# A routed-attention and adapter kernel: feed-forward part joined to the attention block, adapter weights split early, b2 added on VectorE, last head summed in two partial sums a tile

## The edit

The second block is gone: each engine goes from the attention code straight into its own `feed_forward_...` function, and only semaphores order the two parts. TensorE begins the transposes once `out_done` says that the last banks are read, and takes each group of four tiles as soon as `out_merged` covers it. The tensors of the feed-forward part are laid over those of the heads. The adapter's weights are split after output tile 2. Two of the four `up_b` additions of GpSimd come after the last `z_lo`. `b2` is added by VectorE in four steps of 128x1024. Head 7 has two partial sums: ScalarE begins two terms, both of the first half tile, VectorE adds six, GpSimd merges two.

```diff
-        PARTS = 3
+        PARTS = 2
-        BEGUN = [[(0, 0), (1, 1)], [(0, 2)]]
-        ADDED = [[(2, 0), (3, 1)], [(2, 0), (3, 1), (1, 2)]]
+        OUT_BEGUN = [(0, 0), (1, 1)]
+        OUT_ADDED = [[(2, 0), (3, 1)], [(0, 0), (1, 1), (2, 0), (3, 1)]]
...
-        with nc.Block() as block:
-            @block.sync
-            ...
+        def feed_forward_sp(sp, one):
+            sp.wait_ge(ctx_done, GB * B)
...
         def feed_forward_pool(pool):
+            pool.wait_ge(out_merged, NT)
+            pool.wait_ge(upb_in, 16 * B)
+            for g in range(GB):
+                add_up_bias(g)
             ... mask ...
+            pool.wait_ge(z_lo_done, NG)
+            for g in range(GB, NG):
+                add_up_bias(g)
             pool.wait_ge(lnb_in, 16 * B)
-            add_b(0)
-            for g in range(NG):
-                rows = slice(g * GT, (g + 1) * GT)
-                nc.gpsimd.tensor_tensor(acc[:, rows, :], acc[:, rows, :],
-                                        b2_row[:, :].unsqueeze(1).to_broadcast([P, GT, D]),
-                                        ALU.add).then_inc(resid_done, 1)
-            add_b(1)
+            for b in range(B):
+                add_b(b)
...
         def feed_forward_pe(pe):
             def inputs(g):
+                pe.wait_ge(out_merged, (g + 1) * GT)
...
+            pe.wait_ge(out_done, 2 * NT)
...
         # ScalarE, head 7's outputs
+                for n in range(1, NT):
+                    output(n)
+                    if n == 2:
+                        act.wait_ge(down_in, 16 * B)
+                        nc.scalar.activation(down_hi[:], down_raw, ACT.Copy).then_inc(wsplit_hi, 1)
+                        act.wait_ge(up_in, 16 * B)
+                        nc.scalar.activation(up_hi[:], up_raw, ACT.Copy).then_inc(wsplit_hi, 1)
+                feed_forward_act(act)
...
         # VectorE, head 7's outputs
                 for i in range(1, 2 * NT):
                     output(i)
+                    if i == 5:
+                        dve.wait_ge(wsplit_hi, 1)
+                        nc.vector.tensor_tensor(down_lo[:], down_raw, f32(down_hi[:]), ALU.subtract).then_inc(
+                            wsplit_lo, 1)
+                        dve.wait_ge(wsplit_hi, 2)
+                        nc.vector.tensor_tensor(up_lo[:], up_raw, f32(up_hi[:]), ALU.subtract).then_inc(wsplit_lo, 1)
+                feed_forward_dve(dve)
...
         def feed_forward_dve(dve):
+            def residual(g):
+                rows = slice(g * GT, (g + 1) * GT)
+                dve.wait_ge(x_ready, XU)
+                dve.wait_ge(accup_done, NG)
+                nc.vector.tensor_tensor(acc[:, rows, :], acc[:, rows, :],
+                                        b2_row[:, :].unsqueeze(1).to_broadcast([P, GT, D]),
+                                        ALU.add).then_inc(resid_done, 1)
             tokens("x", 0, x_hi, x_lo)
             tokens("x", 1, x_hi, x_lo)
-            split_down()
             tokens("x", 2, x_hi, x_lo)
             tokens("x", 3, x_hi, x_lo)
-            split_up()
...
             statistics(3)
+            residual(0)
+            residual(1)
             normalise(2)
             normalise(3)
             block_diagonal(1)
             output(0)
             hidden(1)
+            residual(2)
+            residual(3)
             tokens("n", 2, n_hi, n_lo)
```

More of the change, by code:

```diff
@@ L103, in build @@
         lng_in = sem("lng_in")
+        tail = ExitStack()
+        LORA = HID // D
+        WU = DC * HID // BANK
+        KD = BANK // D
+        UPT = BANK // D
+        UB = TB // UPT
+        XU = NG * DC
+        W1U = DC * HID // BANK
+        WTU = W1U + HT * D // BANK
+        down_hi = sb(tail, "down_hi", [P, B, DC, P], F32R)
+        down_lo = sb(tail, "down_lo", [P, B, DC, P], F32R)
+        up_hi = sb(tail, "up_hi", [P, B, D], F32R)
+        up_lo = sb(tail, "up_lo", [P, B, D], F32R)
@@ new lines, in build @@
+        w1e_lo = sb(tail, "w1e_lo", [P, DC, HID], F32R)
+        w2e_hi = sb(tail, "w2e_hi", [P, HT, D], F32R)
+        w2e_lo = sb(tail, "w2e_lo", [P, HT, D], F32R)
+        w2_raw = sb(tail, "w2_raw", [P, DC, HID])
+        w_sum = sb(tail, "w_sum", [P, WU, BANK])
+        w1_raw = flat3(w_sum).rearrange("p (t d) -> p t d", d=D)
+        GR = 2
+        g32 = sb(tail, "g32", [P, GR, BANK])
+        g_hi = sb(tail, "g_hi", [P, HT, BANK], F32R)
+        g_lo = sb(tail, "g_lo", [P, HT, BANK], F32R)
@@ new lines, in build @@
+        z, z_hi, z_lo = flat3(w1T).rearrange("p (g n) -> p g n", g=NG), g_hi, g_lo
+        assert DC * HID == NG * BANK and NG <= HT
+        ff_banks = [ps(tail, f"bank{i}", [P, BANK]) for i in range(8)]
+        tail.close()
+        downb_in = sem("downb_in")
+        lnb_in = sem("lnb_in")
+        w1_in = sem("w1_in")
+        w2_in = sem("w2_in")
+        ffnb_in = sem("ffnb_in")
+        tok_in = sem("tok_in")
+        stored = sem("stored")
+        wsplit_hi = sem("wsplit_hi")
+        wsplit_lo = sem("wsplit_lo")
@@ new lines, in build @@
+        x_ready = sem("x_ready")
+        x_hi = sem("x_hi")
+        x_lo = sem("x_lo")
+        z_ready = sem("z_ready")
+        z_f32 = sem("z_f32")
+        z_hi_done = sem("z_hi_done")
+        z_lo_done = sem("z_lo_done")
+        accup_done = sem("accup_done")
+        resid_done = sem("resid_done")
+        up_ready = sem("up_ready")
+        up_added = sem("up_added")
+        stat_done = sem("stat_done")
+        var_done = sem("var_done")
+        rstd_done = sem("rstd_done")
+        std_done = sem("std_done")
@@ new lines, in build @@
+        unit_done = sem("unit_done")
+        scaled_done = sem("scaled_done")
+        normed_done = sem("normed_done")
+        wt_ready = sem("wt_ready")
+        wt_done = sem("wt_done")
+        n_ready = sem("n_ready")
+        n_hi = sem("n_hi")
+        n_lo = sem("n_lo")
+        mask_one = sem("mask_one")
+        mask_done = sem("mask_done")
+        bd_done = sem("bd_done")
+        m_ready = sem("m_ready")
+        m_sum = sem("m_sum")
+        m_hi = sem("m_hi")
+        m_lo = sem("m_lo")
@@ new lines, in build @@
+        f1_ready = sem("f1_ready")
+        gelu_done = sem("gelu_done")
+        ghi_done = sem("ghi_done")
+        glo_done = sem("glo_done")
+        f2_ready = sem("f2_ready")
+        f2_done = sem("f2_done")
+        order = [("x", g) for g in range(NG)] + [("z", g) for g in range(NG)]
+        order += [("up", b) for b in range(B)] + [("wt", 0), ("n", 0), ("m1", 0), ("m2", 0), ("f1", 0), ("n", 1)]
+        order += [("f2", 0), ("f1", 1), ("n", 2), ("n", 3), ("m1", 1), ("f2", 1), ("m2", 1)]
@@ new lines, in build, with ff_bank @@
+        order += [("f1", 2), ("f2", 2), ("f1", 3), ("f2", 3)]
+        assert NG == 4 and B == 2
+        per = {"x": DC, "z": 1, "up": UB, "wt": WTU, "n": DC, "m1": WU, "m2": WU, "f1": HT, "f2": GT}
+        uses = [(kind, i, j) for kind, i in order for j in range(per[kind])]
+        reader = {"x": x_lo, "z": z_hi_done, "up": up_added, "wt": wt_done, "n": n_lo, "m1": m_sum, "m2": m_sum,
+                  "f1": ghi_done, "f2": f2_done}
+        def ff_bank(kind, i, j):
+            return ff_banks[uses.index((kind, i, j)) % 8]
@@ new lines, in feed_forward_act, with tokens, down, weights @@
+        def feed_forward_act(act):
+            def tokens(kind, g, ready, done):
+                for c in range(DC):
+                    act.wait_ge(ready, g * DC + c + 1)
+                    nc.scalar.activation(tokT_hi[:, c, g * BANK:(g + 1) * BANK], ff_bank(kind, g, c)[:, :],
+                                         ACT.Copy).then_inc(done, 1)
+            def down(g):
+                act.wait_ge(z_ready, g + 1)
+                bias = down_b[:, g // GB:g // GB + 1]
+                src = ff_bank("z", g, 0)[:, :]
+                nc.scalar.activation(z[:, g, :], src, ACT.Relu, bias=bias).then_inc(z_f32, 1)
+                nc.scalar.activation(z_hi[:, g, :], src, ACT.Relu, bias=bias).then_inc(z_hi_done, 1)
+            def weights():
+                act.wait_ge(z_lo_done, NG)
+                for n in range(WTU):
+                    act.wait_ge(wt_ready, n + 1)
+                    if n < W1U:
+                        c, q = divmod(n, HT // GT)
+                        dst = w1T[:, c, q * BANK:(q + 1) * BANK]
+                    else:
+                        dst = w2T[:, (n - W1U) * KD:(n - W1U + 1) * KD, :].rearrange("p t d -> p (t d)")
+                    nc.scalar.activation(dst, ff_bank("wt", 0, n)[:, :], ACT.Copy).then_inc(wt_done, 1)
+            def deviations(g):
+                rows = slice(g * GT, (g + 1) * GT)
+                act.wait_ge(var_done, g + 1)
+                nc.scalar.activation(std[:, rows], var_eps[:, rows], ACT.Sqrt).then_inc(std_done, 1)
+            def modulate(b, part):
+                for n in range(WU):
+                    act.wait_ge(m_sum, (2 * b + part) * WU + n + 1)
+                    if part == 0:
```

(193 more changed lines are left out.)

666 lines of the change are left out of this document (180 added, 486 removed).

## The program it belongs to

```python
# x: [2, 1024, 256] f32; attention with 8 heads, 8 experts a head for values and outputs, 2 chosen per token
gate_v, gate_o = sel_gate(y, sel_v_w), sel_gate(y, sel_o_w)      # y = cond(x)
v   = einsum('bshep,bshe->bhsp', einsum('bsd,hedp->bshep', y, v_w), gate_v)
att = softmax(einsum('bhqp,bhkp->bhqk', q, k) * SCALE)
ctx = einsum('bhqk,bhkp->bqhp', att, v)
x   = x + einsum('bshep,hepd->bsd', ctx[:, :, :, None] * gate_o[..., None], o_w)
# adapter and layer norm on the new x, with the weights of one profile per batch row
z = relu(x @ down_w + down_b);  y = x + z @ up_w + up_b;  n = layernorm(y) * ln_g + ln_b
# feed-forward; m1 and m2 are outer products of tokens 1 to 16 of n
h   = gelu(n @ W1.T + scale * (n @ m1.T) + b1)
out = x + h @ W2.T + scale * (h @ m2.T) + b2
```

## Where the time went without the edit

| | |
|---|---|
| median of 3 runs | 1372.02 us (1371.82 to 1374.9) |
| the profiled execution: its own time, its span | 1371.85 us, 1369.8 us |
| busy share over the span: PE, DVE, ACT, POOL | 95%, 72%, 49%, 56% |
| head 7's outputs, PE's period for one tile of 12 matmuls (first matmuls into `turn` at 1186.86 and 1192.30, two tiles apart) | 2.72 us |
| ACT idle ahead of the fourth output tile, at 1161.72, ended by POOL's first merge | 10.65 us |
| end of PE's last output matmul | 1195.18 us |
| DVE subtraction 128x512 from SBUF with POOL idle (`g_lo`, line 2154) | 0.69 us |
| mean granted clock of PE, 1180 to 1195 us | 1.00 |
| mean granted clock of PE, 1203 to 1209 us | 0.59 |
| mean granted clock of PE, 1240 to 1250 us | 0.60 |
| DVE busy, 1250 to 1270 us | 19.65 of 20 us |
| PE busy, 1260 to 1270 us | 5.42 of 10 us |

### Its profile

The page is one execution under the profiler, slowest core; times in us unless marked ns, Lnnn a source line. Parts: engine busy times, 40 slices in busy tenths (PEclk is TensorE's granted clock), DMA queues, the critical chain, the costliest instruction groups (busy, mean ns, idle before and its releaser), DMA issues. The chain is left out here.

```text
span 1369.8 us, 19948 instructions
## 1 busy us (share of the span) xinstructions
PE 1304.5 (95%) x6922; PEld 1087.1 (79%) x6922; DVE 982.2 (72%) x2044; ACT 677.8 (49%) x1358; POOL 762.8 (56%) x647
## 2 busy tenths in 40 slices
PE   8898999999999999999999999999999897969898
PEld 7676788888888888888888888888888776757798
DVE  5899867676767676767676767676868575769852
ACT  4352636363636363636464646463636353445542
POOL 3115642326574767476747674767476888844200
PEclk9999999999999999999999999999999999977889
DMA  6800212316362745274627462745264945020000
GB/s 184 240 4 1 70 54 72 106 37 180 77 157 47 190 88 159 42 196 86 162 39 197 88 158 40 199 87 161 40 188 89 263 65 93 1 74 1 17 17 31
DMA packets 166230, 136.87 MB, mean 100 GB/s; under 512 B 12629, under 2 KB 161397, under 8 KB 166133
## 3 DMA queue, kind: packets, MB, share of 16 engines
q1 hardware_dynamic: 126708, 91.54, 21.7%
q0 software_dynamic: 39424, 44.07, 18.3%
HBM read 74.72 MB, written 60.82 MB: 99 GB/s over the span
## 5 line engine op out<-in xcount | busy, mean ns | idle before, releaser
L874 POOL DMA_INDIRECT acc<-out_sorted,slot x224 | 346.8, 1548 | 66.7 <-issue 64.4
L1566 DVE SCALAR_TENSOR_TENSOR part_v<-pair,gates_v,part_v 128x128 f32<-128x128 f32 x768 | 216.7, 343 | 121.1 <-ACT part_v L1254 120.9
L860 POOL DMA_INDIRECT ctx_sorted<-rows,slot x224 | 217.8, 972 | 95.6 <-issue 68.1
L1254 ACT ACTIVATE part_v<-pair,gates_v 128x128 f32<-128x128 f32 x256 | 81.7, 364 | 273.1 <-PE pair L1020 273.1
L1592 DVE TENSOR_TENSOR attnT_lo<-turn,attnT_hi 128x512 fp32r<-128x512 f32 x256 | 174.1, 687 | 58.0 <-ACT attnT_hi L1278 57.7
L1278 ACT ACTIVATE attnT_hi<-turn 128x512 fp32r<-128x512 f32 x256 | 151.3, 598 | 80.6 <-PE turn L1078 78.4
L1078 PEld LDWEIGHTS turn<-ident,attn 128*128 128x128 f32 x1024 | 124.3, 141 | 49.8 <-DVE attnT_lo L1592 22.5
L1020 PE MATMUL pair<-wv_hi,yT_hi 128*128 128x512 f32 x512 | 162.6, 399 | 0.1
L1078 PE MATMUL turn<-ident,attn 128*128 128x128 f32 x1024 | 152.4, 274 | 8.9 <-DVE attnT_lo L1592 8.1
L1020 PE MATMUL pair<-wv_hi,yT_lo 128*128 128x512 f32 x512 | 160.8, 395 | 0.0
L1020 PE MATMUL pair<-wv_lo,yT_hi 128*128 128x512 f32 x512 | 160.7, 395 | 0.0
(11 more groups left out here) (328 smaller groups left out, 2952.3 us busy)
## 6 DMA issues: line engine op xcount, KB each, us to landing
out_sorted<-attn SPq DMA_DIRECT2D x70, 512.0 KB, 5.0
sorted_ctx<-ctx_sorted SPq DMA_DIRECT2D x70, 256.0 KB, 4.2
raw<-in_L_ffn_v_w_dram SPq DMA_DIRECT2D x16, 512.0 KB, 5.4
raw<-in_L_ffn_o_w_dram SPq DMA_DIRECT2D x8, 1024.0 KB
ctx_sorted<-zeros SPq DMA_DIRECT2D x2, 2560.0 KB, 15.6
ctx_sorted<-rows,slot POOLq DMA_INDIRECT x224
acc<-out_sorted,slot POOLq DMA_INDIRECT x224, 3.8
acc<-in_x_dram SPq DMA_DIRECT2D x4, 512.0 KB, 5.0
```

The lines of the kernel that those rows point to most:

```text
L860: nc.gpsimd.indirect_dma_start(out=ctx_sorted[h % 2], out_offset=bass.IndirectOffsetOnAxis(ap=slot[:, s, h, b * TB + t:b * TB + t + 1], ax ...
L874: nc.gpsimd.indirect_dma_start(out=acc[:, n, :], out_offset=None, in_=out_sorted[h % 2], in_offset=bass.IndirectOffsetOnAxis(ap=slot[:, s, ...
L1254: nc.scalar.activation(part_v[:, n % RING, e, :], value_banks(t)[:, e * P:(e + 1) * P], ACT.Copy, scale=gates_v[:, n, h, e:e + 1]).then_in ...
L1566: ins = nc.vector.scalar_tensor_tensor(out=part_v[:, n % RING, j, :], in0=value_banks(t)[:, e * P:(e + 1) * P], scalar=gates_v[:, n, h, e: ...
```

## A guess before measuring

TensorE was taken as the bound (outputs, 2.72 us a tile) or standing still, its stands being winnable: -5.7 - 5.9 - 2 - 3 - 0.8 = -17.4, with about 1 us more: 1354 us, 8 in 10 between 1347 and 1361.

## On the chip

New time over old: 0.9884, so faster.

The changed kernel takes 1357.09 us (median of 6 runs, 1353.87 to 1360.07) against 1372.67 us before on the same chips: ratio 0.9884, 95% interval 0.9865 to 0.9903. It is 1.2% faster; 1354 us had been forecast, with 1347 to 1361 as the range. The six times lie in two groups, 1353.87 to 1355.44 us and 1358.74 to 1360.07 us, and the median lies between them. The profiled execution of the change took 1358.74 us (the upper group) with a span of 1357.0 us; PE was busy 96%, DVE 72%, ACT 49% and POOL 55% of it.

The account below looks back on a forecast made before the run.

Parts of the forecast that it names:

- The block change: Ahead of the transposes: TensorE's 7.73 us idle shrinks to a wait for VectorE's last four terms, about -5.7 us.
- The held subtraction: After the transposes: TensorE's 5.88 us idle behind down_lo goes once it is split early, about -5.9 us.
- The clock: After the two stands: 32 transposes and 24 adapter matmuls run partly at full clock, about -2 us.
- The further 1 us: In the weight modulation: about 1 us more won if the clock stays up there.
- b2 on VectorE: Feed-forward: moving b2 off GpSimd frees 5.5 us on VectorE; two of four 1.3 us additions come back, -3 us net.
- The ring of three tiles of partial sums: In head 7's outputs: GpSimd's first merge ends 0.8 us sooner and so does the ring's stall, -0.8 us.
- The way to the other side: Output tiles: six chained terms need 4.2 us, +19 us; four b2 additions +5 us; about 1379 us; slower, chance 0.03.

Follow-up runs that it names:

- 17.1 in the second: The changed kernel as it is, run once more beside the kernel before (1374.2 us): 1357.06 us, ratio 0.9881.

## Review

### Why the forecast came out right, and where its terms did not

The main cause of the 15.6 us: TensorE stood still twice at the change from attention to feed-forward, 7.73 us at the change of block and 5.88 us behind one held VectorE subtraction, and ran at a reduced clock after each. The change reduces the first stand to 1.81 us, removes the second, and with them 3.9 us of slow clock (32 transposes 6.10 to 3.71 us, granted clock 0.59 to 1.00; 24 adapter matmuls 7.33 to 5.85 us). Counted from TensorE's last output matmul, the first matmul of `up`, the adapter's second product, comes 15.9 us sooner. The hidden layer is computed for four groups of 512 tokens; at its end for the second group 15.4 us are left.

- **The block change, forecast 5.7 us: right.** The forecast was that TensorE would wait only for VectorE's last four terms. TensorE's wait fell by 5.92 us. With a second block put back alone, the wait was 7.47 us, the clock in the transposes 0.53 and the first adapter matmul 8.45 us later; 7.2 us of that reached the end of the second group's hidden layer. The timed median rose by 5.0 us, but that of the change lies between two groups of times, 1353.9 to 1355.4 and 1358.7 to 1360.1 us, so differences of a few us between medians size nothing closely.
- **The held subtraction, forecast 5.9 us: right in size in this trace, and GpSimd is shown as what held it.** The forecast was that down_lo, split early, leaves the path. In the kernel before, with only GpSimd's additions moved behind it, down_lo took 0.68 us while weights landed at 372 GB/s; with only the weight loads moved, it took 7.01 us. The Trainium skill, "SBUF — State Buffer", section "Who interferes with whom", says that a VectorE instruction with two SBUF inputs contends with a GpSimd instruction that reads SBUF, and that DMA never contends with a compute engine. Both halves of that agree with these two runs. The same section of the Trainium skill says that one with at most one SBUF input, outside the modes that use both ports, does not contend; the trace agrees, as the tokT_lo subtractions, one input of which lies in PSUM, took 0.69 us beside the additions. The layer norm's var_eps, whose one tensor input lies in SBUF, was held nevertheless (1.91 us instead of 0.17); whether it ran in such a mode, no run here shows. What is not shown either is how long one is held: with the weights split late and the four additions in a row in the joined kernel, down_lo took 0.85 us amid them; in the old kernel it took 7.00, through the last three of four. So the forecast took one trace's hold for the price of a late split, which it is not in the joined kernel. There, splitting early and parting the additions, undone together, were worth 3.5 us at the first matmul of `up` and only 0.4 us at the end of the second group's hidden layer.
- **The clock, forecast 2 us (and 1 more in the weight modulation): undersized, then of the wrong sign.** It gave 3.9 us up to `up`. The further 1 us did not come: the 24 matmuls of the weight modulation took 11.85 us at a granted clock of 0.59, where they had taken 10.58 us at 0.66, so 1.3 us were lost.
- **Not forecast: 2.4 us lost between the first matmul of `up` and the first of the hidden layer.** The second pair of up_b additions, put behind the last z_lo (the low part of the adapter's middle result), meets var_eps, an instruction on 128x4 elements: it took 1.91 us instead of 0.17, ended with the additions, and everything of the first batch stands behind it. That is 1.7 us. The modulation's 1.3 us come on top, and 0.6 us is won in the transposes between the two. With the additions in a row ahead of it, var_eps took 0.17 us and this stretch 27.10 us, as before the change (26.97) and not 29.39.
- **b2 on VectorE, forecast 3 us: oversized.** VectorE's first eight g_lo (the low parts of the first group's hidden layer) take 9.2 us instead of 15.7, and TensorE is 8.4 us further ahead at the end of that group's output product, but VectorE paces what follows. With b2 back on GpSimd alone, the end of the second group's hidden layer came 2.1 us later and the kernel took 3.2 us more. That only one of the two pairs of additions costs time was right: with b2 left out altogether, the second group's hidden layer ended 3.0 us sooner, and the next output product followed it after 5.3 us either way. The one pair cost 3.0 us instead of its 2.36: TensorE's stand there was 5.25 us with it and 2.99 without, and the matmuls behind the stand took 7.90 and 7.34 us.
- **The ring of three tiles of partial sums, forecast 0.8 us for a shorter first merge: not seen.** From GpSimd's first merge to the last output matmul it is 36.42 us before and 36.36 and 34.99 in two traces of the change, and 36.30 with three partial sums put back; that kernel was as fast (1355.69 us). Two traces of one kernel differ by more than the 0.8 us, so these runs bound the term and do not measure it.
- **The way to the other side** (six chained terms take VectorE over TensorE's 2.72 us a tile, 19 us lost) did not come: the six took 2.44 us, and the wait ahead of them was 0.28.

Summed: 15.9 us won up to `up`, 2.4 lost up to the hidden layer, 1.9 won from there to its end for the second group, which is near the 2.1 us of b2 alone: 15.4 us. The forecast's 17.4 (18.4 with the clock) was 2 to 3 us over. Its two largest terms held to 0.2 us. The clock term was 2 us under, and b2, the ring, the further clock and the held var_eps were missed the other way; that these errors partly cancelled is luck. The timed difference of the medians is 15.6 us in the first comparison and 17.1 in the second; the two profiled spans differ by only 12.8 us, because the last output matmul ended at 1195.18 us in the profile of before and between 1196.57 and 1199.53 us in the nine others, two of which are of the old kernel with one wait more.

### What to carry to other kernels

Look for TensorE's stands at a seam between stages, and count the clock after each stand as part of its price: here 13.6 us of stands carried 3.9 us of slow matmuls. GpSimd's additions on SBUF held VectorE subtractions with two SBUF inputs (7.00 us instead of 0.69) and left those with one input in PSUM alone (0.69 us). Place such work where VectorE reads PSUM, and look at what runs beside it in the new place: moved behind one victim, the additions took the next four, which then lasted 10.73 us together. When one engine is freed and another paces the next stretch, read the gain at the end of that stretch: b2 on VectorE was worth 8.5 us at the end of the first group's output product and 2.1 us at the end of the next hidden layer.

### What the runs showed of the hardware that was not expected

- A held VectorE instruction does not always get in at the next boundary between GpSimd instructions. A row of four 128x1024 additions took 9.28 us (2.32 each) while down_lo waited through the last three, 10.34 us when VectorE got in between, and 10.78 us when four g_lo got in one by one at 2.7 us apiece. What decides it was not settled. The Trainium skill, "SBUF — State Buffer", section "Summary: rules for kernel authors", says that of such a pair the one that issues second is blocked until the first has finished. Taken one instruction at a time, that would give down_lo 3.0 us at most, an estimate from one addition of 2.32 us and its own 0.69; the measured 7.00 and 7.01 us differ.
- The clock after the same stand differs from run to run. In both traces of the change TensorE stood 5.2 us in the second group's hidden layer, and its end came 84.81 and 84.82 us after the last output matmul, but in the stretch after it the granted clock was 0.72 in one and 1.00 in the other, and the span's end was 159.50 and 156.33 us away. By stretch (us, PE, PEld, DVE, ACT, POOL, granted clock, DMA share, GB/s), first the one, then the other:

```profile
1284.00:1289.00 5.00, 5.00 (x10) 1.72 (x9) 5.00 (x8) 1.57 (x4) 0.00 (x0) 0.72 0.00 0
1289.00:1303.00 14.00, 14.00 (x100) 13.80 (x100) 6.58 (x13) 2.42 (x4) 0.00 (x0) 0.86 0.01 1
```
```profile
1283.00:1287.00 4.00, 4.00 (x12) 1.71 (x11) 4.00 (x6) 1.65 (x4) 0.00 (x0) 1.00 0.00 0
1287.00:1299.00 12.00, 12.00 (x99) 11.80 (x98) 7.47 (x14) 2.42 (x4) 0.00 (x0) 1.00 0.01 1
```

  That is 3 us, as much as the smaller terms. The first trace is of a run of 1358.74 us and the second of one of 1354.68, one from each of the two groups into which the change's ten times fall; that the clock parts the groups is a reading of these two traces alone. A single time of such a kernel decides nothing below 3 us.
- The attention part had 9 us of slack ahead of the outputs: their first VectorE instruction at 1145.01 or 1153.76 us, their end at 1197.50 or 1196.57 us, since GpSimd's gathers, not TensorE, let the first tiles go.
